# Causal mask of the second cross attention: exponentials taken unmasked, a minimum on VectorE in place of one of two mask matmuls

### What is the reference?

```python
def _L1_xattn_ref(q, k, v, q_norm_w, k_norm_w, w_out):
    q = _rms_norm(q, q_norm_w)
    k = _rms_norm(k, k_norm_w)
    ...
    q = q * cos + _rotate_half(q) * sin
    k = k * cos + _rotate_half(k) * sin
    qg = q.reshape(B, N_KV_HEADS, g, T, hd)
    scores = jnp.einsum('bgnqd,bgkd->bgnqk', qg, k) * scale
    causal = jnp.tril(jnp.ones((T, T), bool))
    scores = jnp.where(causal, scores, jnp.asarray(-1e+30, scores.dtype))
    attn = jax.nn.softmax(scores, axis=-1)
    out = jnp.einsum('bgnqk,bgkd->bgnqd', attn, v)
    ...
    return out @ w_out.T
...
x = x + jnp.tanh(g_xattn[0]) * _L0_xattn_ref(...)
x = x + jnp.tanh(g_ffn[0]) * _L0_ffn_ref(...)
x = x + jnp.tanh(g_xattn[1]) * _L1_xattn_ref(_layernorm(x, axis=-1), ctx_512, ctx_512, ...)
x = x + jnp.tanh(g_ffn[1]) * _L1_ffn_ref(...)
```

### What does the change do?

The second mask matmul goes (the one into the bank from which the exponentials are taken); the first, ahead of the maxima, stays. The exponentials of the diagonal blocks are taken without a mask. VectorE then replaces each tile's diagonal blocks, 128x512 numbers of four heads, by their minimum with a 128x128 block that holds 3e38 where a key counts and 0 where it doesn't: four such operations a group, 64 in all. The block is made once, from a transposed mask in PSUM. TensorE's products with the exponentials wait for these minima, and GpSimd's sum waits for the first two of a group and stands one unit later in its order. A semaphore is merged into another, with higher counts.

```diff
@@ -1509,6 +1509,8 @@
     stage = t("stage", [P, STAGES, ROOM])
     wabs, wtot, winv = t("wabs", [P, NP]), t("wtot", [P, 2]), t("winv", [P, 2])
     own = t("own", [P, GROUP])
+    cap = maskf
+    CAPPED_AT, LAST_UNIT = (LAG + 4, LAG + 8, LAG + 11, LAG + 12), (3, 7, 9, 10)
 
     s_ps = [ps(f"c_s{k}", [P, SEQ], where=ph) for k in range(2)]
     e_ps = [ps(f"c_e{k}", [P, SEQ], where=ph) for k in range(3)]
@@ -1536,7 +1538,8 @@
         s("av_done"), s("av_read"), s("den_done"), s("rden_ready"), s("expanded"), s("attn_ready"))
     y_done, y_read = s("y_done"), s("y_read")
     w_loaded = [s(f"w_loaded{k}") for k in range(STAGES)]
-    wabs_ready, wtot_ready, wtot_done, w_scale_ready = s("wabs_ready"), s("wtot_ready"), s("wtot_done"), s("w_scale_ready")
+    wabs_ready, wtot_done, w_scale_ready = s("wabs_ready"), s("wtot_done"), s("w_scale_ready")
+    cap_done = s("cap_done")
     scaled_ready, clipped, w_ready = s("w_scaled"), s("w_clipped"), s("w_ready")
 
     def region(slot, k):
@@ -1659,7 +1662,7 @@
         def _(pool):
             def summed(G):
                 slot = G % 2
-                pool.wait_ge(e_read, exp_of(G, 7))
+                pool.wait_ge(cap_done, TILES * G + 2)
                 if G:
                     pool.wait_ge(den_done, G)
                 nc.gpsimd.tensor_tensor(psum[:], region(slot, 0)[:, :, P:], region(slot, 1), ALU.add).then_inc(psum_ready, 1)
@@ -1687,11 +1690,11 @@
                 b = u // SPAN + 1
                 if b < BATCH:
                     prepare(b, u % SPAN)
-                G, r = group(u - LAG - 7)
+                G, r = group(u - CAPPED_AT[1])
                 if r == 0 and 0 <= G < GROUPS:
                     summed(G)
                 if u == INPUTS_AT:
-                    pool.wait_ge(w_scale_ready, 2)
+                    pool.wait_ge(w_scale_ready, 4)
                     inputs.setup(pool)
                 if INPUTS_AT < u <= INPUTS_AT + 2:
                     inputs.scales(pool, u - INPUTS_AT - 1)
@@ -1741,6 +1744,18 @@
                                         s_ps[u % 2][:, 0:heads * (i + 1) * P].rearrange("p (n k) -> p n k", n=heads),
                                         axis=AX, op=ALU.max, negate=True).then_inc(max_ready, 1)
 
+            def cap_made():
+
+                dve.wait_ge(early_done, EARLY + 1)
+                nc.vector.tensor_scalar(cap[:], den_ps[:, 0:P], -1.0, 3.0e38, ALU.is_ge, ALU.mult).then_inc(setup, 1)
+
+            def capped(G, k):
+
+                dve.wait_ge(e_read, exp_of(G, LAST_UNIT[k]))
+                diagonal = region(G % 2, k)[:, :, 0:P]
+                nc.vector.tensor_tensor(diagonal, diagonal, cap[:].rearrange("p (o q) -> p o q", o=1).broadcast_to([P, GROUP, P]),
+                                        ALU.min).then_inc(cap_done, 1)
+
             def row_parts(G):
                 dve.wait_ge(max_ready, (G + 1) * PER)
                 if G >= 2:
@@ -1776,8 +1791,8 @@
 
             def weight_scales():
                 dve.wait_ge(wabs_ready, NP)
-                nc.vector.tensor_reduce(wtot[:, 0:1], wabs[:, 0:GATES], axis=AX, op=ALU.add).then_inc(wtot_ready, 1)
-                nc.vector.tensor_reduce(wtot[:, 1:2], wabs[:, GATES:], axis=AX, op=ALU.add).then_inc(wtot_ready, 1)
+                nc.vector.tensor_reduce(wtot[:, 0:1], wabs[:, 0:GATES], axis=AX, op=ALU.add).then_inc(w_scale_ready, 1)
+                nc.vector.tensor_reduce(wtot[:, 1:2], wabs[:, GATES:], axis=AX, op=ALU.add).then_inc(w_scale_ready, 1)
 
             def weight_inverses():
                 dve.wait_ge(wtot_done, 1)
@@ -1785,13 +1800,14 @@
                                         ALU.mult, ALU.max).then_inc(w_scale_ready, 1)
                 nc.vector.tensor_scalar(w1_scale[:, 1:2], den_ps[:, 1:2], 1.0 / (INTER * DIM), 1e-5,
                                         ALU.mult, ALU.max).then_inc(w_scale_ready, 1)
-                dve.wait_ge(w_scale_ready, 2)
+                dve.wait_ge(w_scale_ready, 4)
                 nc.vector.reciprocal(winv[:], w1_scale[:]).then_inc(w_scale_ready, 1)
 
             nc.vector.tensor_copy(mask[:], maskf[:]).then_inc(setup, 1)
             for k in range(EARLY):
                 if EARLY_BY[k] == "dve":
                     early_out(k)
+            cap_made()
             choices()
             nc.vector.tensor_reduce(own[:], ident[:, AUG:FULL].rearrange("p (n c) -> p n c", n=GROUP), axis=AX, op=ALU.add
                                     ).then_inc(setup, 1)
@@ -1800,6 +1816,10 @@
                     maximum(u)
                 if u % PER == PER - 1 and u < UNITS:
                     row_parts(u // PER)
+                for k in range(TILES):
+                    G, r = group(u - CAPPED_AT[k])
+                    if r == 0 and 0 <= G < GROUPS:
+                        capped(G, k)
                 G, r = group(u - TOTALLED - 1)
                 if r == 0 and 0 <= G < GROUPS:
                     inverse_sums(G)
@@ -1843,7 +1863,7 @@
                 fill = ROWS_FILL[G]
                 act.wait_ge(e_done, fill + 1)
                 if G == 0:
-                    act.wait_ge(setup, 6)
+                    act.wait_ge(setup, 7)
                 for n in range(GROUP):
                     nc.scalar.activation(qaT[AUG:FULL, G % KV_HEADS * GROUP + n, :], row_ps[fill % 3][AUG:FULL, 0:SEQ],
                                          ACT.Copy, scale=own[AUG:FULL, n:n + 1]).then_inc(rows_read if n < GROUP - 1 else e_read, 1)
@@ -1872,7 +1892,7 @@
 
             def scale_piece(q):
                 act.wait_ge(w_loaded[(NP + q) % STAGES], 16 * ((NP + q) // STAGES + 1))
-                act.wait_ge(w_scale_ready, 3)
+                act.wait_ge(w_scale_ready, 5)
                 which = 0 if q < GATES else 1
                 chunk = stage_of(NP + q)
                 nc.scalar.activation(chunk, chunk, ACT.Copy, scale=winv[:, which:which + 1], bias=MAGIC).then_inc(scaled_ready, 1)
@@ -1985,10 +2005,8 @@
                 width = WIDTH[k]
                 h = grp * GROUP + n
                 for m in range(heads):
-                    nc.tensor.matmul(e_ps[fill % 3][:, m * width:(m + 1) * width], kT[0:FULL, b % 2, grp, k * P:(k + 1) * P],
-                                     qaT[0:FULL, h + m, k * P:], start=True, stop=False)
-                    last = nc.tensor.matmul(e_ps[fill % 3][:, m * width:m * width + P], mask[:], ident_b[:],
-                                            start=False, stop=True)
+                    last = nc.tensor.matmul(e_ps[fill % 3][:, m * width:(m + 1) * width], kT[0:FULL, b % 2, grp, k * P:(k + 1) * P],
+                                            qaT[0:FULL, h + m, k * P:], start=True, stop=True)
                 last.then_inc(e_done, 1)
 
             def weigh(G, k):
@@ -1998,7 +2016,7 @@
                         pe.wait_ge(av_read, G)
                     if b and grp == 0:
                         pe.wait_ge(values_loaded, 16 * b)
-                pe.wait_ge(e_read, exp_of(G, (3, 7, 9, 10)[k]))
+                pe.wait_ge(cap_done, TILES * G + k + 1)
                 for n in range(GROUP):
                     last = nc.tensor.matmul(av_ps[n * HD:(n + 1) * HD, k * P:], values[b % 2][:, k, grp * HD:(grp + 1) * HD],
                                             region(G % 2, k)[:, n, :], start=(k == 0), stop=(k == TILES - 1))
@@ -2008,7 +2026,7 @@
             def total(G):
                 take("tr", rden_ready, G + 1)
                 pe.wait_ge(psum_ready, G + 1)
-                pe.wait_ge(e_read, exp_of(G, PER - 1))
+                pe.wait_ge(cap_done, TILES * (G + 1))
                 parts = [region(G % 2, 0)[:, :, 0:P]] + [psum[:, :, i * P:(i + 1) * P] for i in range(TILES - 1)]
                 parts = [(i, part) for i, part in enumerate(parts)] + [
                     (i, region(G % 2, k)[:, :, (i - k) * P:(i - k + 1) * P]) for k in (2, 3) for i in range(k, TILES)]
@@ -2036,8 +2054,10 @@
 
             for k in range(EARLY):
                 turn(k)
+            pe.wait_ge(setup, 1)
+            take("tr", setup, 2)
+            nc.tensor.matmul(den_ps[:, 0:P], mask[:], ident_b[:], start=True, stop=True).then_inc(early_done, 1)
             pe.wait_ge(early_read, EARLY)
-            pe.wait_ge(setup, 1)
             for u in range(END):
                 if u < UNITS:
                     scores(u)
@@ -2046,7 +2066,7 @@
                 if u == TOTALLED:
                     pe.wait_ge(psetup, 6)
                 if u == EXPANDED:
-                    pe.wait_ge(setup, 5)
+                    pe.wait_ge(setup, 6)
                 if u == PROJECTED:
                     pe.wait_ge(wo_loaded, 16)
                 if 0 <= u - LAG < UNITS:
@@ -2072,8 +2092,8 @@
                     if r == 0 and G % KV_HEADS == KV_HEADS - 1 and 0 <= G < GROUPS - KV_HEADS:
                         project(G // KV_HEADS, i)
                 if u == SUM_END + 1:
-                    pe.wait_ge(wtot_ready, 2)
-                    take("tr", w_scale_ready, 2)
```

(2 more changed lines are left out.)

### What does the profiler show before the change?

The page is one execution under the profiler, slowest core; times in us unless marked ns, Lnnn a source line. Parts: engine busy times, 40 slices in busy tenths (PEclk is TensorE's granted clock), DMA queues, the critical chain, the costliest instruction groups (busy, mean ns, idle before and its releaser), DMA issues. The chain is left out here.

```text
span 803.8 us, 13366 instructions
## 1 busy us (share of the span) xinstructions
PE 654.4 (81%) x4982; PEld 353.3 (44%) x4982; DVE 639.3 (80%) x979; ACT 616.9 (77%) x845; POOL 387.5 (48%) x494
## 2 busy tenths in 40 slices
PE   8863276777767776678989988798999979999996
PEld 6431133333324332445555555455555534555553
DVE  3689999999999899898687587856645439999994
ACT  3787699899778898378996588649965626988885
POOL 1116516476597668367266136521211415666652
PEclk9986589799879997868999999899999989999999
DMA  8900220000000000432232012112210000001011
GB/s 308 406 13 0 97 61 2 0 1 1 0 1 0 1 1 1 151 121 73 83 113 87 1 38 73 51 37 77 80 40 2 2 37 0 27 28 40 27 41 52
DMA packets 21904, 43.70 MB, mean 54 GB/s; under 512 B 3920, under 2 KB 8528, under 8 KB 21072
## 3 DMA queue, kind: packets, MB, share of 16 engines
q1 hardware_dynamic: 21840, 42.85, 15.3%
HBM read 38.61 MB, written 4.19 MB: 53 GB/s over the span
## 5 line engine op out<-in xcount | busy, mean ns | idle before, releaser
L1740 DVE TENSOR_REDUCE c_nmax<-c_s 128x1 f32<-128x384 f32 (+3 forms) x176 | 108.3, 633 | 71.2 <-PE c_s L1960 70.9
L1861 ACT ACTIVATE c_probs<-c_e 128x512 f32<-128x512 f32 (+1 forms) x176 | 93.2, 558 | 44.2 <-PE c_e L1990 43.4
L1665 POOL TENSOR_TENSOR c_psum<-c_probs 128x1536 f32<-128x1536 f32 x16 | 56.7, 3542 | 132.1 <-ACT c_probs L1861 132.1
L1418 PE MATMUL b_y<-w2q,b_q2T 128*128 128x512 bf16 x256 | 74.3, 445 | 41.6 <-ACT b_q2T L1318 20.5
L1957 PE MATMUL c_s<-c_kT,c_qaT 96*128 96x128 f16 (+3 forms) x256 | 73.4, 320 | 25.9 <-DVE c_nmax L1740 23.4
L2308 PE MATMUL d_gu<-gateq,d_xqT 128*128 128x512 bf16 (+1 forms) x384 | 83.5, 361 | 0.3
L1389 PE MATMUL b_up<-shared,b_xqT 128*128 128x512 bf16 x256 | 72.8, 411 | 2.5 <-ACT hidden L1284 2.5
L1988 PE MATMUL c_e<-c_qaT,c_kT 104*128 104x512 f16 (+3 forms) x256 | 70.7, 310 | 3.0 <-ACT c_qaT L1848 2.3
L1418 PEld LDWEIGHTS b_y<-w2q,b_q2T 128*128 128x128 bf16 x256 | 26.3, 109 | 80.4 <-issue 35.5
L1957 PEld LDWEIGHTS c_s<-c_kT,c_qaT 96*128 96x128 f16 x256 | 25.5, 101 | 72.4 <-DVE c_nmax L1740 50.3
L1960 PE MATMUL c_s<-c_mask,ident_b 128*128 128x128 bf16 x256 | 52.4, 229 | 0.0
(11 more groups left out here) (246 smaller groups left out, 1822.2 us busy)
## 6 DMA issues: line engine op xcount, KB each, us to landing
c_stage<-in_gateT SPq DMA_DIRECT2D x16, 704.0 KB, 4.0
c_stage<-in_downT SPq DMA_DIRECT2D x6, 768.0 KB, 4.4
xs<-in_x SPq DMA_DIRECT2D x4, 1024.0 KB, 14.3
a_w1f<-in_w1T SPq DMA_DIRECT2D x2, 2048.0 KB, 16.5
hidden<-in_w2T SPq DMA_DIRECT2D x2, 2048.0 KB, 22.3
out<-xs SPq DMA_DIRECT2D x16, 256.0 KB, 2.0
b_ln_g<-in_ln_g SPq DMA_DIRECT2D x1, 1024.0 KB, 4.8
b_ln_b<-in_ln_b SPq DMA_DIRECT2D x1, 1024.0 KB, 7.0
```

The costliest lines, as they stand in the source:

```text
L1418: last = nc.tensor.matmul(y_ps[:], q2T[:, n % 2, c, :], w2q[:, c, :], start=(c == 0), stop=(c == IC - 1))
L1665: nc.gpsimd.tensor_tensor(psum[:], region(slot, 0)[:, :, P:], region(slot, 1), ALU.add).then_inc(psum_ready, 1)
L1740: nc.vector.tensor_reduce(nmax[:, G % 2, i, n:n + heads], s_ps[u % 2][:, 0:heads * (i + 1) * P].rearrange("p (n k) -> p n k", n=heads), ax ...
L1861: nc.scalar.activation(probs[:, G % 2, at:at + width], e_ps[fill % 3][:, 0:width], ACT.Exp).then_inc(e_read, 1)
```

### What were the times without the change?

| | before |
|---|---|
| median of 3 runs | 804.38 us (804.09 to 806.78) |
| profiled execution, its own time / span | 805.56 us / 803.8 us |
| PE busy | 654.4 us (81%) |
| DVE busy | 639.3 us (80%) |
| ACT busy | 616.9 us (77%) |
| POOL busy | 387.5 us (48%) |

### What was expected?

TensorE was taken to bound most of the attention stage, VectorE its first 45 us. From 804.4 us, minus 15 for removed matmuls, plus 4 and 8 for delays, it forecast 801.5 us, range 793 to 811.

### What happened to the run time?

New time over old: 1.0124, so slower.

The changed kernel took 814.87 us (814.27 to 816.21), the kernel before 804.74 us on the same chip: a ratio of 1.0124, 95% interval 1.0101 to 1.0147. It is slower by about 10.1 us. The profiled execution spans 812.7 us.

What follows compares the result with a forecast made beforehand.

Steps and rivals of the forecast that it cites:

- Where TensorE sets the pace: Attention stage: TensorE bounds most of it (38.06 us busy of 40 in 380 to 420), VectorE its first 45 us.
- what its matmuls are worth: TensorE in the attention stage: removing 256 mask matmuls, pipelined at 0.06 us each, gives back about 15 us at full clock.
- 76% busy: VectorE between the projections: 30.48 us busy of 40 in 380 to 420; four minima a group bring it above 90%.
- The delays charged for the minima: VectorE in the attention stage: about 4 us in the first 45 us, 8 us for maxima that come later elsewhere.
- The price of one minimum: VectorE: each of 64 minima of 128x512 takes 0.69 us, together 44 us.
- The lower clock: Between projections: VectorE bounds, less busy TensorE gets a lower clock, delays some 20 us, about 810 us; slower overall 0.35.
- 70.9 us of waiting: VectorE's idle time before its maxima: the minima fit in it on the whole, but much lies at the projections.

### Why was the prediction wrong?

**The main cause.** The change moves work from TensorE, which couldn't give the time back, to VectorE, which was already nearly full where it matters. Taking the 256 mask matmuls away alone made the kernel 3.5 us faster. Keeping them and adding the minima, 54.3 us of VectorE's time in the changed kernel, made it 13.6 us slower. The sum of the two, 10.1 us, is the measured difference.

**Where TensorE sets the pace, and what its matmuls are worth.** The prediction said that TensorE bounds most of the stage, took 0.06 us from one matmul's start to the next, and credited 256 x 0.06, about 15 us. This is the step that failed, and it makes 11.5 of the 13.4 us between the forecast of 801.5 us and the measured 814.9. With nothing but these matmuls gone the gain was 3.5 us. In that kernel's stage TensorE was busy 10.7 us less and idle 6.7 us more, so the stage was 4.0 us shorter. TensorE waited more for VectorE's maxima, 27.2 us instead of 23.4. Of the 4.7 us by which its busy time fell short of the 15.4, a lower clock makes about 3 in the two executions traced (TensorE's busy time times what the clock lacked of full speed: 7.0 us instead of 4.0); over all runs the two kernels' clocks overlap, so that part isn't shown to be the removal's. A TensorE busy 38.06 us of the 40 from 380 to 420 us isn't bound to turn each saved matmul into time. VectorE, 76% busy there in the mean, was full in places, and TensorE less busy beside it (the kernel before; TensorE busy first, VectorE third):

```profile
402.00:406.00 4.00, 3.48 (x39) 1.76 (x32) 4.00 (x10) 3.87 (x7) 1.01 (x3) 1.00 0.44 167
```

**The delays charged for the minima.** The prediction charged 12 us, 4 in the first 45 us and 8 elsewhere. The sum was close: 13.6 us with the mask matmuls kept and the minima added. That is partly luck, as its place was off. In the changed kernel the first 45 us lost little. The loss is in four of the middle intervals from one group's row transposes to the next group's, in which VectorE prepares the next sequence, and in the tail behind the last group's. The four intervals grew from 66.5 to 79.4 us, the tail from 22.8 to 27.3. VectorE was busy 73.0 of those 79.4 us, TensorE idle 18.1 us instead of 8.3.

**The price of one minimum.** Forecast 0.69 us, 44 us in all; measured 0.851 us and 54.3 us. A minimum that started while GpSimd summed two key tiles ended only after the sum. In the timeline of the changed kernel (start us, us) the sum ends at 420.25 us and the minimum at 420.79:

```profile
416.80 3.45 POOL L1668 TENSOR_TENSOR c_psum<-c_probs 128x1536 f32<-128x1536 f32 x1 [0.63 <-DVE c_probs L1756]
...
418.77 2.02 DVE L1756 TENSOR_TENSOR c_probs<-c_probs,maskf 128x512 f32<-128x512 f32 x1
```

With the sum cut to 128x4 numbers the minima took 43.9 us, and the kernel was 3.7 us faster than the changed one. The Trainium skill, "SBUF — State Buffer", section "SBUF: two separate sides", says that VectorE and GpSimd share one pair of ports, held for a whole instruction, also by a VectorE operation with two SBUF inputs where the GpSimd one reads SBUF; the trace agrees, with 2.02 us against 0.69. By that sentence the sum beside them should have been in the price.

**The lower clock.** The prediction named it only for the case against its forecast: VectorE becomes the bound, the clock falls, the delays come to 20 us instead of 12 against the same 15 us, about 810 us. VectorE did become the bound in places and the clock did fall, but the sum was another one: the delays were 13.6 us, and the 15 us were 3.5. Three windows of 4 us of the changed kernel (TensorE busy first, the clock third from the end):

```profile
402.00:406.00 4.00, 3.28 (x37) 1.49 (x33) 4.00 (x10) 3.53 (x6) 1.01 (x1) 1.00 0.70 203
406.00:410.00 4.00, 2.16 (x18) 0.92 (x22) 4.00 (x8) 3.01 (x6) 1.01 (x3) 0.72 0.06 18
410.00:414.00 4.00, 4.00 (x62) 3.29 (x55) 1.96 (x10) 0.14 (x1) 3.11 (x8) 0.50 0.70 244
```

VectorE is full for 8 us, TensorE waits and is busy 2.16 us of 4, the clock falls to 0.50 of 2.4 GHz, and then TensorE, full again, works at 1.2 GHz while VectorE is busy 1.96 us of 4. In the kernel before, the clock stood at 1.00 over these groups. In the four intervals the lengths times what the clock lacked of full speed come to 8.7 us instead of 1.7. The missing matmuls don't make the loss by way of the clock: with all of them kept and the minima added, the clock still fell, to 0.95 in 380 to 420 us, and the kernel was slower still, 819.15 us. The Trainium skill, "TensorE: Matmul & The Clock Gate", section "What's actually happening", says that the gate follows how busy TensorE has been; the windows agree.

**Waits and order.** With the minima cut to 128x4 numbers the kernel took 805.43 us, 10.3 us less than with full ones, so most of the price is VectorE's time. What is left above the kernel with neither minima nor mask matmuls, 3.3 us, lies in the tail: with the short minima the last row transposes started at 622.58 us, no later than the 623.36 us without any, but from there to the stage's end it took 26.7 us instead of 22.5. In the tail of the changed kernel TensorE waited 5.8 us for a last minimum, which stood behind the next network's inputs. Moving the minima ahead of them gained only 0.5 us: that wait fell to 1.5 us, but the one for the reciprocal, now behind the inputs, rose from 1.7 to 4.2 us, and the next network took longer.

### What carries over to other kernels?

Where two engines hand work to each other unit by unit, look at windows of a few microseconds, not at the mean of 40: an engine that looks 76% busy may be full exactly when the other waits. Work taken from the engine with the higher busy share can then be worth a fraction of its price (3.5 of 15 us here), and work given to the other can cost although it has idle time enough in the mean (13.6 us here, for 54 us of work beside 70.9 us of waiting). When work goes to VectorE, price it beside what GpSimd runs at the same time, and count the low clock that follows TensorE's waits.

### What did the runs show of the hardware?

TensorE's waits cost twice here. Behind a window in which it was busy 2.16 us of 4 (changed kernel) and one with 2.11 us (mask matmuls removed alone), the clock stood at 0.50 and 0.77 for the next 4 us, in which TensorE was fully busy. The second came about with nothing but TensorE's work removed, in the one execution traced (0.80 and 0.77 at 422 to 430 us, where it had been 1.00).

A short operation isn't spared beside GpSimd's sum: 64 minima of 128x4 numbers took 18.8 us, 0.155 us in the median and 2.964 us at most, and that longest one started 0.51 us after a sum did and ended with it. Placing the sum behind all four minima of its group didn't avoid collisions but moved them: the minima kept 53.6 us, and two of VectorE's products with the cosines took 3.8 us instead of 0.69.
